# The attention sum's one-hot products in two f32r halves, split by ScalarE and GpSimd

### What does this kernel compute?

```python
ex = jnp.exp(alpha - amax[dst])
denom = jax.ops.segment_sum(ex, dst, num_segments=n)
attn = ex / jnp.maximum(denom[dst], 1e-10)
out = jax.ops.segment_sum(h_src * attn[..., None], dst, num_segments=n)
...
x = _layernorm(x + _L2_gnn_ref(...), axis=-1)
# fourth layer: h_all = einsum('ni,rio->nro', h, weight), 20 relations
```

### What was edited?

ScalarE rounds two steps of weighted rows at a time to f32r (the high half, in buffers of its own), GpSimd subtracts that from the rows in place (the low half), and TensorE makes each step as two f32r products, high and low, with one-hots in f32r. The buffers come from srcf, types, A and work; so the last layer's row index is computed ahead of the softmax, and srcf is loaded for it after the last step. GpSimd weighs chunk c + 1 before it makes the low halves of chunk c.

```diff
@@ buffers
-        srcf = sb("srcf", [P, KP])
-        types = sb("types", [P, 3, KP], U8)
+        srcf, srcf_r = sb_both("srcf", [P, KP])
+        type_words, type_words_r = sb_both("types", [P, 3 * KP // 4])
...
+        HALVES = -(-STEPS // 2)
+        HW_ = 2 * GROW
+        s_row_high = [t.rearrange("p (s c) -> p s c", c=GROW) for t in (
+            A_r[:, 2 * NSC + 16 - HW_:2 * NSC + 16], work_r[:, 1152:1152 + HW_], srcf_r[:, 0:HW_], type_words_r[:, 0:HW_])]
+        s_row_low = [ring_r[:, m * 2:m * 2 + 2, :] for m in range(U // 2)]
...
@@ SyncE, sum
-                sp.wait_ge(v_idx, 2)
-                sp.dma_start(srcf[:, 0:STEPS], walk_dst[:, 0:STEPS]).then_inc(v_walk, 16)
...
                 store_unit(NW1 - 1, 1)
+                sp.wait_ge(s_done, STEPS)
+                sp.wait_ge(v_idx, 2)
+                sp.dma_start(srcf[:, 0:STEPS], walk_dst[:, 0:STEPS]).then_inc(v_walk, 16)
@@ GpSimd, sum
-                for c in range(CHUNKS):
+                def weighed(c):
                     rows_ = s_rows[c % 4][:, :, HEADS:GROW].rearrange("p k (h d) -> p k h d", d=HD)
...
+                def low(m):
+                    pool.wait_ge(s_split_high, m + 1)
+                    pool.tensor_tensor(s_row_low[m % 8], ring[:, m % 8 * 2:m % 8 * 2 + 2, :], s_row_high[m % 4].bitcast(F32),
+                                       ALU.subtract).then_inc(s_split_low, 1)
+
+                weighed(0)
+                for c in range(CHUNKS):
+                    if c + 1 < CHUNKS:
+                        weighed(c + 1)
+                    for m in (2 * c, 2 * c + 1):
+                        if m < HALVES:
+                            low(m)
@@ VectorE: the index (2.7 us) moves from tick 2 of the sum to the softmax, after its first loop
+                dve.scalar_tensor_tensor(idx[:, 0:TILES], srcf[:, 0:TILES], float(walk3.rels), types[:, walk3.tcol, 0:TILES],
+                                         ALU.mult, ALU.add).then_inc(v_idx, 1)
@@ ScalarE, sum
+                def row_high(m):
+                    act.wait_ge(s_exp, m // 2 + 1)
+                    act.wait_ge(s_weighed, m // 2 + 1)
+                    if m >= 4:
+                        act.wait_ge(s_done, 2 * (m - 4) + 2)
+                    act.activation(s_row_high[m % 4], ring[:, m % 8 * 2:m % 8 * 2 + 2, :], ACT.Copy).then_inc(s_split_high, 1)
...
+                for m in range(3):
+                    row_high(m)
...
+                        if s % 2 == 1 and 3 <= s // 2 + 3 < HALVES:
+                            row_high(s // 2 + 3)
@@ TensorE, sum
-                        pe.wait_ge(s_weighed, c + 1)
-                        pe.wait_ge(s_exp, c + 1)
+                    m = s // 2
+                    if s % 2 == 0:
+                        pe.wait_ge(s_split_high, m + 1)
+                        pe.wait_ge(s_split_low, m + 1)
                     if s >= SB:
                         pe.wait_ge(s_added, s - SB + 1)
-                    pe.matmul(ps[:, s % SB, 0:GROW], s_marks[:, s % (2 * CH), :], s_rows[c % 4][:, s % CH, :], start=True, stop=True).then_inc(s_done, 1)
+                    pe.matmul(ps[:, s % SB, 0:GROW], s_marks[:, s % (2 * CH), :], s_row_high[m % 4][:, s % 2, :], start=True, stop=False)
+                    pe.matmul(ps[:, s % SB, 0:GROW], s_marks[:, s % (2 * CH), :], s_row_low[m % 8][:, s % 2, :],
+                              start=False, stop=True).then_inc(s_done, 1)
```

More of the change, by code:

```diff
@@ L93, in build @@
         norm = sb("norm", [P, KP + G])
-        srcf = sb("srcf", [P, KP])
-        types = sb("types", [P, 3, KP], U8)
+        srcf, srcf_r = sb_both("srcf", [P, KP])
+        type_words, type_words_r = sb_both("types", [P, 3 * KP // 4])
+        types = type_words[:, :].bitcast(U8).rearrange("p (n k) -> p n k", n=3)
         idx = sb("idx", [P, KP + RU], I32)
@@ L102, in build @@
         stat = onehot[:, 7, 0:48].rearrange("p (n c) -> p n c", c=8)
-        targets1 = sb("targets1", [P, G * P])
+        targets1, targets1_r = sb_both("targets1", [P, G * P])
         enc = A[:, NSC + 64:NSC + 64 + 4 * HROW].rearrange("p (n e c) -> p n e c", n=2, e=2)
@@ L169, in build @@
         s_rows = [ring[:, c * CH:(c + 1) * CH, :] for c in range(U // CH)]
-        s_marks = targets1[:, :].rearrange("p (s e) -> p s e", e=P)
+        s_marks = targets1_r[:, :].rearrange("p (s e) -> p s e", e=P)
+        HALVES = -(-STEPS // 2)
[3 more added lines that the diff above has]
+        s_row_low = [ring_r[:, m * 2:m * 2 + 2, :] for m in range(U // 2)]
+        s_xt_high_of, s_xt_low_of = (work_r[:, at:at + 512].rearrange("p (u c n) -> p u c n", u=2, c=2) for at in (128, 640))
         s_ex = work[:, 0:4 * CH * HEADS].rearrange("p (c k h) -> p c k h", c=4, h=HEADS)
@@ L175, in build @@
         s_raw = [u[:, 0:1024].rearrange("p (c n) -> p c n", c=2) for u in s_unit]
+        assert WS + WS // 4 <= 2 * NSC + 16 - HW_ and HW_ <= 3 * KP // 4 and 4 * CH * HEADS <= 128
         assert KP % CH == 0 and BLK == CH and WS + WS // 4 <= 2 * NSC and S_BANKS % 2 == 0
@@ L351, in build @@
         s_exp, s_weighed, s_marked, s_done, s_added, s_ln = (sem("s_" + n) for n in ("exp", "weighed", "marked", "done", "added", "ln"))
+        s_split_high, s_split_low = (sem("s_split_" + n) for n in ("high", "low"))
         s_w_high, s_w_low, s_xt_high, s_xt_ready, s_bank_full, s_bank_free = (
@@ L1343, in xt_high_part @@
                     dve.wait_ge(f_turned, 2 * NW1 + p + 1)
-                    dve.tensor_copy(xt_high[:, p % 2, :, :], turned(p)).then_inc(s_xt_high, 1)
+                    dve.tensor_copy(s_xt_high_of[:, p % 2, :, :], turned(p)).then_inc(s_xt_high, 1)
                 def xt_low_part(p):
                     dve.wait_ge(s_xt_high, p + 1)
-                    dve.tensor_tensor(xt_low[:, p % 2, :, :], turned(p), xt_high[:, p % 2, :, :].bitcast(F32), ALU.subtract).then_inc(s_xt_ready, 1)
+                    dve.tensor_tensor(s_xt_low_of[:, p % 2, :, :], turned(p), s_xt_high_of[:, p % 2, :, :].bitcast(F32), ALU.subtract).then_inc(s_xt_ready, 1)
                 window_of = [None]
@@ L1369, in attention_sum @@
                                 mark(c + 2)
-                        if k == 0 and j == 2:
-                            dve.scalar_tensor_tensor(idx[:, 0:TILES], srcf[:, 0:TILES], float(walk3.rels), types[:, walk3.tcol, 0:TILES],
-                                                     ALU.mult, ALU.add).then_inc(v_idx, 1)
                         if k == 0 and 4 <= j < 4 + S_BANKS:
@@ L1860, in bank_products @@
                         pe.wait_ge(s_bank_free, m - 3)
-                    terms = [(xt_high, s_high, c) for c in range(2)] + [(xt_high, s_low, c) for c in range(2)] + [(xt_low, s_high, c) for c in range(2)]
+                    terms = [(s_xt_high_of, s_high, c) for c in range(2)] + [(s_xt_high_of, s_low, c) for c in range(2)] + [(s_xt_low_of, s_high, c) for c in range(2)]
                     for n, (rows, w, c) in enumerate(terms):
```

### What does the profiler show before the change?

How to read it: one execution, slowest core, us unless ns; L and a number is a source line. 1 busy time by engine, 2 the same in 40 slices (tenths; PEclk the granted TensorE clock), 3 DMA queues, 4 the chain that set the end, 5 groups by cost and what they waited for, 6 DMA issues and landing times.

```text
span 7007.4 us, 84741 instructions
## 1 busy us (share of the span) xinstructions
PE 4888.0 (70%) x22799; PEld 3579.9 (51%) x22800; DVE 3860.7 (55%) x9627; ACT 1531.8 (22%) x3075; POOL 3494.0 (50%) x3412
## 2 busy tenths in 40 slices
PE   8999489999955555654555555529999995655455
PEld 7889267777733333332333333317777773333232
DVE  6676465555536555553444444587666663655454
ACT  4555034444410000001111111112333331000000
POOL 0000466666546666655555555513333334666665
PEclk9999789999978776666766767759999997766766
DMA  6888355655533333335555555516776673333333
GB/s 245 329 348 330 119 169 195 202 200 199 198 101 103 112 110 110 110 105 172 189 179 183 192 178 189 186 64 218 241 238 236 234 239 111 97 103 104 104 102 98
DMA packets 403045, 1216.55 MB, mean 174 GB/s; under 512 B 128834, under 2 KB 205100, under 8 KB 351717
## 3 DMA queue, kind: packets, MB, share of 16 engines
q1 hardware_dynamic: 248101, 783.55, 30.5%
q0 software_dynamic: 154560, 428.42, 21.3%
HBM read 623.34 MB, written 588.32 MB: 173 GB/s over the span
## 4 chain that ended last, share of the span: by engine, by line
PE 52%; another core or an unknown queue 18%; DVE 11%; issue 11%; DVEq 5%; SPq 2%; DMA 1%; ACT 0%; POOL 0%; ACTq 0%; POOLq 0%
PE ps L1681 16%; PE ps L1863 10%; PE ps L1705 7%; PE ps L1846 5%; PE ps L1639 5%; PE ps L1621 4%; DVEq L986 4%; PE ps L1801 2%; DVE X L1034 2%; DVE A L1034 1%; DVE W L1021 1%; DVE S L1186 1%; PE ps L1758 1%; SPq L542 1%
## 5 line engine op out<-in xcount | busy, mean ns | idle before, releaser
L696 POOL DMA_INDIRECT ring<-table,idx x2202 | 2111.1, 959 | 1209.0 <-issue 508.4
L1681 PE MATMUL ps<-ring,W 128*128 128x256 f32 x2936 | 990.7, 458 | 490.7 <-DVE A L1034 335.4
L1681 PEld LDWEIGHTS ps<-ring,W 128*128 128x128 f32 x2936 | 592.3, 223 | 799.9 <-issue 424.1
L721 POOL TENSOR_TENSOR ring<-ring,work 128x1024 f32<-128x1024 f32 x208 | 409.4, 1970 | 808.9 <-DMA ring<-rows_dram 808.9
L1681 PE MATMUL ps<-ring,A 128*128 128x256 f32 x1468 | 514.4, 494 | 293.0 <-DVE X L1034 268.8
L1863 PE MATMUL ps<-W_r,work_r 128*128 128x512 f32 x1960 | 704.8, 442 | 0.0
L1034 DVE TENSOR_TENSOR X<-X,ps 128x256 f32 x1660 | 686.8, 414 | 8.6 <-PE ps L1681 4.9
L1195 DVE TENSOR_TENSOR A<-A,ps 128x528 f32<-128x528 f32 x416 | 287.2, 703 | 666.8 <-remote 501.9
L1021 DVE TENSOR_SCALAR W<-iota,srcf,norm 128x128 f32<-128x128 f32 x830 | 292.5, 353 | 559.0 <-remote 378.1
L1021 DVE TENSOR_SCALAR W<-iota,dloc,norm 128x128 f32<-128x128 f32 x830 | 294.2, 355 | 547.4 <-PE ps L1681 408.8
L1021 DVE TENSOR_SCALAR A<-iota,dloc,norm 128x128 f32<-128x128 f32 x830 | 292.4, 353 | 532.5 <-remote 283.5
(11 more groups left out here) (299 smaller groups left out, 8158.5 us busy)
## 6 DMA issues: line engine op xcount, KB each, us to landing
ring<-rows_dram SPq DMA_DIRECT2D x208, 528.0 KB, 4.6
table<-A SPq DMA_DIRECT2D x50, 2048.0 KB, 9.7
table<-A SPq DMA_DIRECT2D x98, 1024.0 KB
table<-X SPq DMA_DIRECT2D x48, 2048.0 KB, 10.6
table<-A SPq DMA_DIRECT2D x49, 1280.0 KB, 5.4
table<-W SPq DMA_DIRECT2D x49, 1280.0 KB, 7.0
rows_dram<-ring SPq DMA_DIRECT2D x52, 1056.0 KB
rows_dram<-A SPq DMA_DIRECT2D x52, 1056.0 KB
```

The costliest lines, as they stand in the source:

```text
L696: pool.indirect_dma_start(out=f_ring[:, m % NR, :], out_offset=None, in_=src, in_offset=bass.IndirectOffsetOnAxis(ap=idx[:, EDGES + m:EDGE ...
L721: pool.tensor_tensor(rows_, rows_, s_ex[:, c % 4].unsqueeze(3).to_broadcast([P, CH, HEADS, HD]), ALU.mult).then_inc(s_weighed, 1)
L1681: pe.matmul(ps[:, n % banks, 0:D], marks_[:, n % G, :], rows, start=True, stop=True).then_inc(wk.step_done, 1)
```

### How long did it take before?

| | before |
| --- | --- |
| median of 3 runs | 7011.12 us |
| the profiled execution: time, span | 7009.17 us, 7007.4 us |
| mean granted clock | 0.813 |
| step products (L1846), first to last start | 4698.6 to 5798.2 us |
| 5000 to 5600 us: windows | 27 |
| same: VectorE busy | 444 us |
| same: ScalarE busy | 195 us |
| one-hot comparison, 128x512 (L1305): shortest, median, longest | 0.676, 0.685, 2.316 us |
| SBUF product of the residual, 128x256 (L1330): same | 0.412, 0.421, 2.162 us |
| add from PSUM, 128x264 (L1366): same | 0.376, 0.429, 0.432 us |
| weighing by GpSimd, 128x1024 (L721): same | 1.913, 1.917, 2.468 us |
| load of a chunk's rows, issue to landing, median | 4.6 us |

### What did the forecast say?

GpSimd, with VectorE's exclusive SBUF operations, was taken to bound the attention sum at 22.7 us per window instead of 22.2: 49 x 0.5 = 25 us more, plus a few us at most for moved copies. Predicted 7035 us, range 6915 to 7150.

### Did it help?

The edit hardly moved the run time (+0.2%).

The kernel after takes 7021.1 us (median of 17 runs, 7006.67 to 7038.21), the kernel before 7008.09 us (17 runs, 6995.8 to 7020.86). The ratio is 1.002, with a 95% interval of 1.0012 to 1.0028: 13 us slower. The profiled execution took 7033.87 us with a span of 7031.9 us, above all but one of the 17 runs. From the first to the last product of a step, the sum took 1116.5 us in it (4707.2 to 5823.7), against 1099.6 before.

What follows compares the result with a forecast made beforehand.

Steps and rivals of the forecast that it cites:

- What TensorE would give back: Attention sum: two f32r products per step, about 0.25 us, cut TensorE's window from 22.2 to 18.8 us, about 165 us over 49 windows.
- GpSimd as the new limit: Attention sum: weighings and subtractions 16.8 us, about 1 us between instructions, plus VectorE's exclusion, make 21.5 to 22.7 us per window.
- three engines close to one another: Attention sum: three engines with nearly equal loads run slower than the slowest alone, so 22.7 us per window was taken.
- VectorE, put near 21 us with its waits: Attention sum: VectorE, 16.5 us per window before, waits at 8 operations for 0.7 to 1 us each.
- The subtraction: GpSimd in the attention sum: 8.5 subtractions of 528 elements per window, about 1.02 us each, 8.7 us together.
- The 1 us a window between instructions: GpSimd in the attention sum: about 1 us per window lost between its instructions, on top of 16.8 us of work.
- VectorE's operations between SBUF operands: Attention sum: they exclude GpSimd's operations, so 3.7 to 4.9 us of them per window goes on top of GpSimd's time.
- The exclusion of the two engines: Attention sum: VectorE operations only in SBUF and GpSimd operations exclude each other, 3.7 to 4.9 us per window; PSUM reads never stretch.
- A late one is no longer hidden: Attention sum: rows land 4.6 us after issue, and with GpSimd full a late row is no longer hidden; no size given.
- The other side of the forecast: Attention sum: GpSimd and VectorE interleave with little loss, window some 20 us, kernel about 6910 us; faster by over 0.2% had 0.40.

### Why was the prediction right?

**The main cause.** The change made TensorE's share of the attention sum cheaper and put more work on GpSimd than GpSimd had time for. Per chunk of four steps GpSimd now has 1.92 us of weighing and two subtractions of 1.31 us, 4.54 us; waiting for VectorE's operations in SBUF stretches them to 561.5 / 112 = 5.01 us, or 547.3 / 112 = 4.89 where the records' overlap is counted once; waiting for rows adds 52.7 / 112 = 0.47 us. With the overlap counted once, that is the 5.36 us a chunk counted from 5000 to 5600 us, against 5.22 when TensorE set the pace (5.39 against 5.31 over the whole sum). With the subtraction alone left out a chunk took 4.80 us and the kernel 0.9865 of the time before, so everything else in the change gains 90 us and the subtraction costs about 108.

**What TensorE would give back.** The prediction took a step of TensorE from 0.45 to 0.25 us, and so a window (17 steps, a finished block of rows, and its part of the last table) from 22.2 to 18.8 us, 165 us in all. The two f32r products start 0.12 us apart, 0.24 a step, and TensorE's busy time where neither the subtraction nor most one-hot comparisons were made was 18.7 us a window. This held. None of it arrived: TensorE fell from 593 to 518 us busy of 600, and leaving out a third of the table products, 227 us of TensorE's work, brought only 24 us, 10 of them behind the last step.

**GpSimd as the new limit.** The prediction added up GpSimd's work and what VectorE keeps it from, 21.5 to 22.7 us a window, and took the top of that, since three engines close to one another would run slower than the slowest alone; no run tests that reason. VectorE, put near 21 us with its waits, was busy for 466 us of 600, 17.7 us a window. The limit held, but three terms were mis-sized and one left open. The subtraction was put at 1.02 us from the weighing's time per element (1.917 us for 1024). It took 1.31 undisturbed: 2.5 ns an element against 1.9, so 8.5 x 0.29 = 2.5 us a window more. The 1 us a window between instructions, for which the prediction had no row, isn't there: each of GpSimd's lines in the timeline starts before the one ahead has ended. VectorE's operations between SBUF operands, taken to keep GpSimd out for 3.7 to 4.9 us a window, stretched GpSimd's own by (5.01 - 4.54) x 4.25 = 2.0 us. Why only by about half is not shown; that some of VectorE's operations fell into GpSimd's wait for rows explains little, since with most of that wait gone the stretch was (5.06 - 4.54) x 4.25 = 2.2 us. That wait, about 2 us a window, the prediction named without a number. 19.3 + 2.0 + 2.0 less 0.5 of overlap is 22.8 us a window, where 22.7 was predicted: the mechanism was right, and that the sum met the count so closely was luck, by errors that cancelled.

**The exclusion of the two engines.** The prediction read from one pair of lines that a VectorE operation between SBUF operands and a GpSimd operation exclude each other. That is borne out, at a lower price than it took. VectorE's one-hot comparison (both operands in SBUF) went from a median of 0.685 us to 1.430, while its addition from PSUM stayed at 0.43. With most comparisons left out, GpSimd's weighing fell from a mean of 2.09 to 1.95 us and its subtractions from means of 1.41 to 1.51 us to 1.34 to 1.36 us, and the kernel from 1.002 to 0.9942 of before. The Trainium skill says as much in "SBUF — State Buffer", section "Who interferes with whom": an instruction of VectorE with two SBUF inputs contends with one of GpSimd that reads SBUF, and the shared pair of ports is an exclusive lock. The traces agree: a comparison that began inside a subtraction ended 0.55 us behind it, and the subtraction after it took 1.77 us instead of 1.30.

**"A late one is no longer hidden".** The prediction said this of rows that land 4.6 us after their issue, with GpSimd full. Right, and the transfer itself was little of it. Rows landed 5.0 us after issue (median, 4907 to 5700 us), against 4.6. SyncE's loads stood in order behind a store that waits for VectorE's normalisation of a finished window. That delay is not new: loads on either side of such a store stood 6.5 us apart before and 6.4 after (medians). Before, GpSimd waited for rows 378 us of 600 while TensorE was busy for 593; now such a delay stops GpSimd. With that store four ticks later, and nothing left out, GpSimd's wait for rows fell from 52.7 to 18.6 us of 600, and the kernel from 1.002 to 0.9975 of the time before. So this order was enough to decide whether the change lost or gained, though it gave back only some 31 us of the gain that was missing.

**The whole.** 25 us were forecast, 0.5 us a window, and 13 measured. In the profiled execution, which was among its slower ones, the steps took 16.9 us longer, 0.35 us a window. The forecast's 22.2 us a window before was a count over 600 us; over the whole sum it was 22.5. The first step also came 10.1 us after the stage's first comparison instead of 6.3, since weighing, copy and subtraction now stand ahead of it. The other 4 us of that execution's 24.7 lie before and behind the stage and were not examined. The other side of the forecast, 6910 us if the two engines interleave with little loss, needed a window of 20 us. With all the work in place it was not reached; with the later store and the comparisons left out a window took 4.69 x 4.25 = 19.9 us. The granted clock did fall after a stop of TensorE (0.97 of full speed over the 600 us, 1.00 before). What that cost was not measured by itself, but TensorE was not the limit.

### What carries over to other kernels?

When an engine is the limit and work is moved off it, first write down the receiving engine's whole budget for one period, with the exact form of the new operation, and leave room in it: here 4.54 us of GpSimd's work in a period of 5.22 us looked like room, and 0.47 us of stretching and 0.47 us of waiting for rows used it up. Count VectorE's operations between SBUF operands into GpSimd's time, and GpSimd's into theirs. Then read the queue that feeds the filled engine for entries that wait for something else, also those that cost nothing before: one store four ticks later turned this change from 0.2% slower into 0.25% faster.

### What did the runs show of the hardware that was not expected?

- GpSimd's subtraction of two full SBUF operands took 1.30 us for 528 elements, 2.5 ns each; its product with an operand broadcast over 32 elements took 1.91 us for 1024, 1.9 ns each. The Trainium skill, "GPSIMD Engine Reference", section "Elementwise — side-by-side cycle accounting", gives about 2.6 cycles at 1.2 GHz for an element with two inputs; as an estimate from that page, 528 elements are 1.14 us, and the trace's 1.30 us would hold 0.16 us of start. By the same figure 1024 elements would be an estimated 2.22 us, and the trace has 1.91; the measurement decides. That the broadcast makes the difference was not tested.
- Very small operations of VectorE were held as well: the maximum of 8 elements with a constant (0.16 us at its shortest) took up to 1.88 us beside GpSimd's work, its mean 0.76 us after against 0.53 before, while its reciprocal and the statistics of a row did not stretch (means 0.19 and 0.42 us, before and after).
- After TensorE had stood still for 2.58 us and resumed at 5311.56, its granted clock was 1.00 up to 5312.0 us, 0.50 from 5312.5 to 5315.5 and 1.00 again from 5316 on.
